# An LSTM mixture behind attention: VectorE's cells and choices ahead of the second group's chain

## The chip, the cores and the metric

The kernel runs on the 8 cores of one Trainium2 chip. Each core has a matrix engine (TensorE, in rows PE, its weight loads PEld), a vector engine (VectorE, DVE), an activation engine (ScalarE, ACT), GpSimd (POOL) and SyncE (SP). They run independently and wait for one another by semaphores; each does its own instructions in the order in which the program writes them. No core needs another's data. The time of a run is device microseconds of the slowest core.

## The reference

```python
h = tokens(x); h = concat([h, txt], axis=1)            # 4 x 709 x 128
h = h + attention_block(layernorm(h))                  # 8 heads, relative bias, layer norm, MLP with GELU, layer norm
h = h + experts(layernorm(h))

def experts(x):                                        # x: 4 steps x 709 tokens x 128
    logits = x @ router_w + router_b                   # 8 experts, the best 2 of each token and step
    top_vals, top_idx = top_k(logits, 2); rw = softmax(top_vals)
    mask[k, e] = top_idx[k] == e
    for k in 2, e in 8:                                # an LSTM over the 4 steps, input 0 where the token did not choose e
        i, f, g, o = split((mask[k, e] * x_t) @ Wi[e] + h @ Wh[e] + b[e])
        c = sigmoid(f) * c + sigmoid(i) * tanh(g); h = sigmoid(o) * tanh(c); y = h @ Wo[e] + bo[e]
    return sum over k, e of mask * rw * y
```

The four images of the batch are the four steps of the LSTM. A token's state in an expert depends on which of the earlier steps it chose that expert in.

## The kernel before

Each core computes 90 tokens of its own (NQ), for all four images; keys and values of the 709 tokens are computed by every core. The program has two phases, `front_phase` (tokens, attention) and `expert_phase`, parted by a meeting of all engines.

The four images are worked in two **groups** of two (0 and 1). After attention each group goes through a chain of small steps: `project`, `first_residual` and its norm, `turn_tokens`, the MLP (`mlp_inner`, `gelu`, `mlp_outer`), `second_residual`, `third_residual`, `third_norm`, `turn_tokens`, `route`, `choose_experts`, `choice_weights`, `lay_out_routes`, `turn_routes`, `keep_routes`. The means and variances of a norm come from VectorE (`norm_stats`), the reciprocal root from GpSimd (`norm_rstd`). The first group's chain is done in the first phase but for its end; the second group's is worked between the units of the expert phase.

`expert_phase` works 32 **units** (step st from 0 to 3, expert e from 0 to 7; unit u = 8 st + e). A unit is three or four gates of one expert: TensorE multiplies (`unit`: the recurrent product L1429 and the input product L1430), ScalarE takes sigmoid and tanh from PSUM (`gate_values`), GpSimd multiplies two gates (`inputs`, L1290), VectorE makes the cell (`forget`, `cell`), ScalarE its tanh (`tanh_c`), VectorE the hidden state (`hidden`, L1351). Units of step 0 have 91 columns (90 tokens and one zero input), those of steps 1 and 2 have 181 or 180, those of step 3 have 90. Where a later step's unit starts from a state that depends on the token's earlier choices, VectorE picks it by a mask: `choose1`, `choose2`, `choose3` (copies with a mask, L1335). Units 8 to 15 wait for `choose1`, units 16 to 23 for `choose2`, units 24 to 31 for `choose3`. GpSimd first fills the place of the other state (`fill1`, `fill2`). Masks and weights come from the routes, which TensorE spreads over the partitions (`spread0` for steps 0 and 1, `spread1` for steps 2 and 3, L1453) and ScalarE copies out (`read_spread0`, `read_spread1`). An `output` (L1447) multiplies weighted hidden states some slots after their unit.

The order of the work is written out by hand. On each engine a loop runs over **slots** u, and statements such as `if u == 7:` put a step of the second group into a slot; `due(u, 2, 3)` gives the experts whose unit of step 2 is three slots on. The place of a statement within a slot is its place on the engine.

`keep_busy` (L209) issues matmuls of 512 columns whose result nobody reads. Before, they stand at three places in the first phase only, the last of them six at its end.

## Time and profile before

| | |
|---|---|
| median of 3 runs | 195.53 us (194.09 to 196.51) |
| profiled execution | 195.06 us |
| span of its slowest core (core 7) | 193.0 us |
| spans of cores 0 to 7 | 188.3, 187.8, 192.2, 192.8, 191.8, 191.3, 188.8, 193.0 us |
| mean granted clock of cores 0 to 7 | 0.991, 1.000, 0.964, 0.965, 0.964, 0.982, 0.982, 0.965 |
| TensorE busy, core 7 | 170.0 us (88%) |
| VectorE, ScalarE, GpSimd busy | 124.8, 115.6, 76.3 us |

A share of busy time is a mean over the whole span. The granted clock is the share of TensorE's full clock (2.4 GHz) that it had; a stretch at 0.50 ran at 1.2 GHz. The profile's page and answers are of core 7 unless a core is named. In a row of the timeline, "x8" merges eight instructions, whose time is from the first one's start to the last one's end, and the brackets behind give the engine's idle time just before and what ended it. A matmul of f32 shows as two instructions.

### The profile page before, as it was taken

Reading aid. Unit: us, or ns where it says so; the run is one execution under the profiler, and the core shown is the slowest. Engines: PE = TensorE matmul, PEld = TensorE weight load, DVE = VectorE, ACT = ScalarE, POOL = GpSimd, SP = SyncE. Lnnn points to the kernel's source line nnn. Section 1 sums busy time; section 2 is a strip of 40 time slices with the busy share of each in tenths; the row PEclk is TensorE's granted clock in tenths of the full one; section 3 lists DMA queues with packets and bytes.
Section 4 is the critical chain, followed back from the end, with each engine's and each line's share of the span. In section 5 each row is a group of like instructions: output and inputs, shape, how many; then the busy total and the mean of one; then the engine's idle time right before and its main releaser. Section 6 shows DMA issues by size and latency. Waiting matters only on the chain. (4 is left out here: it accounts for less than half of the span.)

```text
span 193.0 us, 4465 instructions; the slowest of 8 cores (187.8 to 193.0 us)
## 1 busy us (share of the span) xinstructions
PE 170.0 (88%) x1521; PEld 147.1 (76%) x1521; DVE 124.8 (65%) x444; ACT 115.6 (60%) x314; POOL 76.3 (40%) x164
## 2 busy tenths in 40 slices
PE   7968779797799899999887599879799999999993
PEld 2767656676688798778766598769698888999991
DVE  5005966847774978895587604877858799955343
ACT  0200358497767578478725787656468778756561
POOL 0020867943510380241132504745436355334231
PEclk9999979999999999999999759999979999999999
DMA  6999924899950598910000000000000000000000
GB/s 165 235 314 285 275 71 110 185 228 209 196 103 7 151 211 321 295 54 0 3 0 0 5 0 2 0 0 3 0 0 3 2 13 0 3 0 10 3 0 21
DMA packets 7272, 16.81 MB, mean 87 GB/s; under 512 B 1746, under 2 KB 3426, under 8 KB 6994
## 3 DMA queue, kind: packets, MB, share of 16 engines
q1 hardware_dynamic: 6290, 14.11, 29.0%
q10 hardware_dynamic: 960, 2.43, 4.4%
q8 instruction: 12, 0.20, 0.5%
q14 instruction: 10, 0.08, 0.2%
HBM read 13.44 MB, written 0.18 MB: 71 GB/s over the span
## 5 line engine op out<-in xcount | busy, mean ns | idle before, releaser
L1231 ACT ACTIVATE e_gate<-ps,k_b 128x181 f32<-128x181 f32 (+3 forms) x120 | 39.0, 377 | 18.2 <-PE ps L1430 17.0
L1430 PE MATMUL ps<-k_n2T,k_Wi 128*128 128x90 f32 (+1 forms) x240 | 43.3, 277 | 0.0
L1430 PEld LDWEIGHTS ps<-k_n2T,k_Wi 128*128 128x128 f32 x240 | 39.7, 201 | 0.2
L1429 PE MATMUL ps<-e_start,k_Wh 128*128 128x181 f32 (+1 forms) x128 | 34.0, 348 | 2.6 <-DVE e_start L1335 2.6
L1290 POOL TENSOR_TENSOR e_ig<-e_gate 128x181 f32<-128x181 f32 (+2 forms) x24 | 11.3, 470 | 34.4 <-ACT e_gate L1231 34.4
L1429 PEld LDWEIGHTS ps<-e_start,k_Wh 128*128 128x128 f32 x128 | 19.8, 195 | 5.1 <-DVE e_start L1335 3.3
L673 ACT ACTIVATE f_logits<-f_logits,f_top 120x709 f32<-120x709 f32 x18 | 16.0, 887 | 10.7 <-DVE f_top L854 10.7
L1025 PE MATMUL ps<-f_kS,f_q_hi 128*120 128x512 f32 (+1 forms) x48 | 17.6, 366 | 1.0 <-DMA f_kS<-f_k_lo 1.0
L854 DVE CUSTOM_DVE_ANT_0 f_logits<-ps,f_bias 120x709 f32<-120x709 f32 x18 | 16.0, 894 | 3.6 <-issue 3.6
L1035 PE MATMUL ps<-k_ident,f_logits 120*128 120x120 f32 x108 | 14.8, 268 | 3.4 <-ACT f_shared L657 1.7
L921 PE MATMUL ps<-f_w_tok,f_shared 128*128 128x128 f32 (+5 forms) x120 | 14.8, 280 | 2.7 <-DMA f_shared<-in_patches 2.5
L921 PEld LDWEIGHTS ps<-f_w_tok,f_shared 128*128 128x128 f32 (+5 forms) x120 | 13.7, 166 | 4.4 <-DMA f_shared<-in_patches 3.2
L1035 PEld LDWEIGHTS ps<-k_ident,f_logits 120*128 120x128 f32 x108 | 11.6, 140 | 5.8 <-issue 2.4
L881 DVE COPY f_shared<-ps 128x360 f32<-128x360 f32 x24 | 12.7, 530 | 4.2 <-PE ps L1035 3.8
L582 ACT ACTIVATE k_Wi<-k_Wh,f_shift,f_rstd 128x128 f32<-128x128 f32 x16 | 6.6, 484 | 14.8 <-POOL f_shift L734 14.8
L1025 PE MATMUL ps<-f_kS,f_q_lo 128*120 128x512 f32 (+1 forms) x48 | 14.2, 331 | 0.0
L501 POOL TENSOR_TENSOR f_oT<-f_oT,f_inv 128x90 f32<-128x90 f32 x7 | 2.5, 364 | 27.2 <-DVE f_inv L887 27.1
L1447 PE MATMUL ps<-k_Wo,e_hs 128*90 128x128 f32 x64 | 12.3, 285 | 1.1 <-POOL e_hs L1299 1.0
L1429 PE MATMUL ps<-e_state,k_Wh 128*128 128x90 f32 x64 | 12.1, 271 | 0.0
L657 ACT ACTIVATE f_shared<-ps 128x360 f32<-128x360 f32 x24 | 11.2, 465 | 1.1 <-PE ps L1035 1.0
L801 DVE BATCH_NORM_STATS2 f_stats<-k_Wh 128x6 f32<-128x128 f32 x16 | 3.5, 281 | 12.8 <-DMA k_Wh<-in_text 12.8
L1351 DVE TENSOR_TENSOR e_state<-e_gate,e_tc 128x181 f32<-128x181 f32 (+1 forms) x16 | 7.5, 468 | 5.9 <-ACT e_tc L1238 5.4
(158 smaller groups left out, 370.6 us busy)
## 6 DMA issues: line engine op xcount, KB each, us to landing
k_Wi<-in_Wi SPq DMA_DIRECT2D x1, 2048.0 KB, 10.8
k_Wh<-in_Wh SPq DMA_DIRECT2D x1, 2048.0 KB, 16.8
f_bias<-in_bias SPq DMA_DIRECT2D x6, 332.3 KB, 9.0
f_shared<-in_patches ACTq DMA_DIRECT2D x3, 574.0 KB, 10.7
k_Wh<-in_text SPq DMA_DIRECT2D x4, 384.0 KB, 14.6
f_kS<-f_k_hi SPq DMA_DIRECT2D x8, 177.5 KB, 3.8
f_kS<-f_k_lo SPq DMA_DIRECT2D x8, 177.5 KB, 4.6
k_w_mlp<-in_w_mlp SPq DMA_DIRECT2D x2, 256.0 KB, 7.3
```

What stands on the lines that cost most here:

```text
L657: act.activation(probs_at(n, 0), turned_at(0), ACT.Copy).then_inc(S["turned_act"], 1)
L673: act.activation(logits_at(n)[:, 0:T], logits_at(n)[:, 0:T], ACT.Exp, bias=s["top"][:, n:n + 1], scale=-1.0).then_inc(S["exp_done"], 1)
L854: dve.tensor_tensor_reduce(logits_at(n)[:, 0:T], scores_at(n)[:, 0:T], s["bias"][:, n % RT, :], -1.0, HIGHEST, ALU.add, ALU.min, s["top"][ ...
L881: dve.tensor_copy(probs_at(n, 1), turned_at(1)).then_inc(S["turned_dve"], 1)
L921: return pe.matmul(tokens_psum(b, t)[0:m, :], patches[0:rows, b, k, first:first + m], w_tok[0:rows, k, :], start=k == 0, stop=k == PCH - 1)
L1025: ins = pe.matmul(scores_at(n)[:, x:y], q, s["kS"][:, g, b % RING, x:y], start=part == "q_hi", stop=part == "q_lo")
L1035: ins = pe.transpose(turned_at(half)[:, t, :], logits_at(n)[:, k0:k0 + P], keep["ident"][0:ROWS, 0:ROWS])
L1231: act.activation(gate(u, g), gate_psum(u, g), ACT.Tanh if g == GG else ACT.Sigmoid, bias=keep["b"][:, UNITS[u][1], g:g + 1]).then_inc(S["g ...
L1290: pool.tensor_tensor(s["ig"][:, rank(u) % 2, 0:WIDTH[st]], gate(u, IG), gate(u, GG), ALU.mult).then_inc(S["ig_ready"], 1)
L1429: pe.matmul(out, keep["Wh"][:, e, cols], begin(u, H), start=True, stop=False)
L1430: ins = pe.matmul(out[:, 0:x.shape[1]], keep["Wi"][:, e, cols], x, start=st == 0, stop=True)
L1447: ins = pe.matmul(y, s["hs"][:, e, st, :], keep["Wo"][:, e, :], start=False, stop=e == E - 1)
```

## The change

Four things are moved or added.

- VectorE: within a slot, `forget`, `cell`, `choose1`, `choose2` and `choose3` now come before the second group's `third_residual` (slot 7), `third_norm` (slot 8), `choose_experts` and `lay_out_routes`; the last two move from slots 10 and 11 to 11 and 12. On GpSimd the `norm_rstd` of `third_norm` goes to the end of slot 7.
- The rest of the second group's chain follows a slot later on TensorE (`turn_tokens`, `route`, `turn_routes` in slots 10, 11, 13) and on ScalarE (`keep_turned`, `choice_weights`, `keep_routes` in 11, 12, 13).
- `spread1`, `read_spread1` and `choose2` come two slots ahead of their unit instead of three.
- `keep_busy`: seven instead of six at the end of the first phase, one ahead of `route` of the first group, three in slot 1. In slot 2 the second group's `mlp_inner` and `gelu` go ahead of the first group's `turn_routes` and `keep_routes`.

```diff
-            keep_busy(pe, keep, ps[:, 2 * BANK:3 * BANK], 6)
+            keep_busy(pe, keep, ps[:, 2 * BANK:3 * BANK], 7)
...
         @block.scalar
...
-                if u == 10:
+                if u == 11:
                     keep_turned(act, keep, C, bank7, 1)
                 gate_values(u, 1)
                 if u == 2:
-                    keep_routes(act, keep, C, bank6, 0)
                     gelu(act, keep, c, C, bank7, 1, 0)
                     gelu(act, keep, c, C, bank4, 1, 1)
-                if u == 10:
+                    keep_routes(act, keep, C, bank6, 0)
+                if u == 12:
                     choice_weights(act, c, C, 1)
-                if u == 12:
+                if u == 13:
                     keep_routes(act, keep, C, bank7, 1)
...
-                for e in due(u, 2, 3):
+                for e in due(u, 2, 2):
                     read_spread1(e)
...
         @block.gpsimd
...
-                if u == 7:
-                    norm_rstd(pool, c, C, 5, NQ)
                 for e in due(u, 1, 3):
                     fill1(e)
...
                 for e in due(u, 2, 4):
                     fill2(e)
+                if u == 7:
+                    norm_rstd(pool, c, C, 5, NQ)
...
         @block.vector
...
-                if u == 7:
-                    third_residual(dve, keep, c, C, 1)
-                if u == 8:
-                    third_norm(dve, keep, c, C, 1)
-                if u == 10:
-                    choose_experts(dve, keep, c, C, bank7, 1)
-                if u == 11:
-                    lay_out_routes(dve, keep, c, C, 1)
                 if u in LATER:
                     forget(u)
                     cell(u)
                 for e in due(u, 1, 2):
                     choose1(e)
-                for e in due(u, 2, 3):
+                for e in due(u, 2, 2):
                     choose2(e)
                 for e in due(u, 2, -1):
                     choose3(e)
+                if u == 7:
+                    third_residual(dve, keep, c, C, 1)
+                if u == 8:
+                    third_norm(dve, keep, c, C, 1)
+                if u == 11:
+                    choose_experts(dve, keep, c, C, bank7, 1)
+                if u == 12:
+                    lay_out_routes(dve, keep, c, C, 1)
...
         @block.tensor
...
             turn_tokens(pe, keep, C, bank5, 0, c["n2"], 2, C["n2_turned"])
+            keep_busy(pe, keep, bank4, 1)
             route(pe, keep, C, bank6, 0)
...
                 if u == 1:
+                    keep_busy(pe, keep, bank4, 3)
                     turn_tokens(pe, keep, C, bank7, 1, c["x1n"], 3, C["x_turned"])
                 if u == 2:
-                    turn_routes(pe, keep, c, C, bank6, 0)
                     mlp_inner(pe, keep, c, C, bank7, 1, 0)
                     mlp_inner(pe, keep, c, C, bank4, 1, 1)
+                    turn_routes(pe, keep, c, C, bank6, 0)
...
-                if u == 9:
+                if u == 10:
                     turn_tokens(pe, keep, C, bank7, 1, c["n2"], 4, C["n2_turned"])
-                if u == 10:
+                if u == 11:
                     route(pe, keep, C, bank7, 1)
-                if u == 12:
+                if u == 13:
                     turn_routes(pe, keep, c, C, bank7, 1)
...
-                for e in due(u, 2, 3):
+                for e in due(u, 2, 2):
                     spread1(e)
```

TensorE at the start of the expert phase, from `turn_tokens` of the first group to the units 3 and 4 (L209 are the unread products, L192 is `mlp_inner`, L222 `turn_routes`):

```order
 L183 MATMUL ps<-k_ident,c_n 128x90 x2
+L209 MATMUL ps<-k_still 128x512
 L215 MATMUL ps<-k_router_w,k_n2T 90x8 x2
 L1430 MATMUL ps<-k_n2T,k_Wi 128x91 x6
+L209 MATMUL ps<-k_still 128x512 x3
 L183 MATMUL ps<-k_ident,c_x1n 128x90 x2
 L1430 MATMUL ps<-k_n2T,k_Wi 128x91 x3
+L192 MATMUL ps<-c_x1T,k_w_mlp 128x180 x4
 L222 MATMUL ps<-k_ident_b,c_rt 32x90 x2
-L192 MATMUL ps<-c_x1T,k_w_mlp 128x180 x4
 L1430 MATMUL ps<-k_n2T,k_Wi 128x91 x6
```

Four unread products are new, and the MLP's first products now stand ahead of the turned routes.

VectorE in slots 7 and 8 (L1335 is `choose1`, L304 to L112 are `third_residual`, L129 is `third_norm`):

```order
+L101 MEMSET e_spare 1x1
+L1335 COPY_PREDICATED e_start<-e_mask,e_start 128x2x90
 L304 SCALAR_TENSOR_TENSOR c_yn<-c_r,c_mom,k_rows 90x128 x2
 L309 SCALAR_TENSOR_TENSOR k_h<-c_yn,c_rstd,k_h0b 90x128 x2
 L108 BN_STATS c_stats<-k_h 90x6 x2
 L112 BN_AGGR c_mom<-c_stats 90x2 x2
-L101 MEMSET e_spare 1x1
-L1335 COPY_PREDICATED e_start<-e_mask,e_start 128x2x90
 L1351 TENSOR_TENSOR e_start<-e_gate,e_tc 128x91
```

The choice for unit 9 moves from behind `third_residual` to ahead of it.

VectorE at the end of `lay_out_routes` (L377 is its last instruction), before, where slot 11's cell and choice follow and then slot 12's:

```order
L381 TENSOR_TENSOR c_w<-c_w,c_rt 90x16
L377 CAST c_rt<-c_w 90x2x8
L1340 TENSOR_TENSOR e_fc<-e_start,e_gate 128x181
L1346 TENSOR_TENSOR e_state<-e_fc,e_ig 128x181
L101 MEMSET e_spare 1x1
L1335 COPY_PREDICATED e_start<-e_mask,e_start 128x2x90
```

and at its start in the changed kernel (L348 is its first instruction), where slot 12's hidden state, cell and choice stand ahead:

```order
L1351 TENSOR_TENSOR e_state<-e_gate,e_tc 128x181
L1340 TENSOR_TENSOR e_fc<-e_start,e_gate 128x181
L1346 TENSOR_TENSOR e_state<-e_fc,e_ig 128x181
L101 MEMSET e_spare 1x1
L1335 COPY_PREDICATED e_start<-e_mask,e_start 128x2x90
L348 CAST c_if<-c_i 90x16
L351 TENSOR_TENSOR c_chose<-k_iota,c_if 90x16 x2
```

The layout moves behind the cells and choices of slots 11 and 12.

## Rows read from the trace of the kernel before

**Rows 1.** Spans and mean granted clock of cores 1 and 7.

```profile
core 1: 187.8 us, clock 1.000
...
core 7: 193.0 us, clock 0.965
```

**Rows 2.** Busy time by stretch, core 7; PEclk is the third number from the end.

```profile
108.00:112.00 4.00, 2.82 (x11) 2.69 (x11) 1.34 (x5) 3.53 (x10) 2.19 (x4) 0.54 0.01 2
...
139.00:143.00 4.00, 4.00 (x19) 3.52 (x19) 1.38 (x6) 2.19 (x9) 1.70 (x4) 0.57 0.00 0
143.00:190.00 47.00, 46.16 (x370) 42.67 (x369) 33.88 (x109) 33.12 (x115) 19.33 (x44) 1.00 0.01 4
```

**Rows 3.** Timeline of core 7, TensorE: start, time (us), operation, idle time before.

```profile
102.39 1.08 PE L175 MATMUL ps<-k_w_out,k_att 128*90 128x128 f32 x8 [0.45 <-PEq L391]
...
109.18 0.33 PE L222 MATMUL ps<-k_ident_b,c_rt 90*32 90x90 bf16 x2 [1.52 <-DVE c_rt L377]
...
119.96 0.57 PE L1429 MATMUL ps<-e_start,k_Wh 128*128 128x181 f32 x2 [0.26 <-DVE e_start L1335]
...
127.70 0.57 PE L1429 MATMUL ps<-e_start,k_Wh 128*128 128x181 f32 x2 [0.98 <-DVE e_start L1335]
...
130.94 0.57 PE L1429 MATMUL ps<-e_start,k_Wh 128*128 128x181 f32 x2
...
137.01 0.38 PE L222 MATMUL ps<-k_ident_b,c_rt 90*32 90x90 bf16 x5 [0.78 <-DVE c_rt L377]
...
138.24 0.57 PE L1429 MATMUL ps<-e_start,k_Wh 128*128 128x181 f32 x2 [0.63 <-DVE e_start L1335]
```

**Rows 4.** Timeline of core 1, TensorE: start of the phase, unit 8, unit 13.

```profile
100.67 1.08 PE L175 MATMUL ps<-k_w_out,k_att 128*90 128x128 f32 x8 [0.45 <-PEq L391]
...
116.41 0.57 PE L1429 MATMUL ps<-e_start,k_Wh 128*128 128x181 f32 x2 [0.56 <-DVE e_start L1335]
...
134.70 0.57 PE L1429 MATMUL ps<-e_start,k_Wh 128*128 128x181 f32 x2 [0.63 <-DVE e_start L1335]
```

**Rows 5.** Timeline of core 7, last work of TensorE and VectorE in the first phase.

```profile
100.48 1.46 PE L209 MATMUL ps<-k_still 128*128 128x512 bf16 x6
...
101.79 0.27 DVE L503 TENSOR_SCALAR k_att<-f_oT,k_b_v 128x90 f32<-128x90 f32 x1
```

**Rows 6.** Timeline of core 1, ScalarE: the copy of the first group's routes.

```profile
107.75 0.31 ACT L255 ACTIVATE k_rtT<-ps 32x180 bf16<-32x180 f32 x1 [0.25 <-PE ps L222]
```

**Rows 7.** Timeline of core 7, VectorE: first and last instructions of `third_residual`.

```profile
120.75 0.75 DVE L304 SCALAR_TENSOR_TENSOR c_yn<-c_r,c_mom,k_rows 90x128 f32<-90x128 f32 x2
...
122.70 0.24 DVE L112 BATCH_NORM_AGGREGATE c_mom<-c_stats 90x2 f32<-90x6 f32 x2
```

**Rows 8.** Timeline of core 7, GpSimd: a fill, the root, unit 8's product.

```profile
120.68 0.33 POOL L1305 COPY e_start<-e_start 128x180 f32<-128x180 f32 x1
...
123.51 0.69 POOL L122 TENSOR_TENSOR c_rstd<-c_veps,c_minus_half 90x2 f32<-90x2 f32 x1
...
124.79 0.50 POOL L1290 TENSOR_TENSOR e_ig<-e_gate 128x181 f32<-128x181 f32 x1
```

**Rows 9.** Timeline of core 1, VectorE, slot 13: cell and choice.

```profile
138.06 0.41 DVE L1346 TENSOR_TENSOR e_state<-e_fc,e_ig 128x181 f32<-128x181 f32 x1
138.40 0.63 DVE L1335 COPY_PREDICATED e_start<-e_mask,e_start 128x180 f32<-128x180 uint16 x1
```

**Rows 10.** Timeline of core 7, VectorE: first and last instructions of `lay_out_routes`.

```profile
133.75 0.30 DVE L348 CAST c_if<-c_i 90x16 f32<-90x16 uint32 x1
...
136.69 0.27 DVE L377 CAST c_rt<-c_w 90x16 bf16<-90x16 f32 x1
```

**Rows 11.** Timeline of core 7: units 19 and 21 on TensorE, slot 19's choice on VectorE.

```profile
157.77 0.57 PE L1429 MATMUL ps<-e_start,k_Wh 128*128 128x180 f32 x2
163.51 0.57 PE L1429 MATMUL ps<-e_start,k_Wh 128*128 128x180 f32 x2
...
162.68 0.56 DVE L1335 COPY_PREDICATED e_start<-e_mask,e_state 128x360 f32<-128x360 uint16 x1
```

**Rows 12.** Busy time by stretch, core 0, columns as in rows 2.

```profile
116.00:120.00 4.00, 3.44 (x16) 3.17 (x16) 3.36 (x16) 2.57 (x13) 2.43 (x6) 0.65 0.01 2
```

## The prediction

> **What bounds the kernel now.** I read the cores first. The time is that of the slowest core, core 7, whose span is 193.0 us inside a profiled execution of 195.06 us (0.47 us under the median of the three runs shown, 195.53). Core 1 needs 187.8 us with a granted clock of 1.000 throughout its span [rows 1], so some 5 us between these cores is clock.
>
> Then the windows of core 7 [rows 2]: TensorE is granted 0.54 of full speed from 108 to 112 us, 0.57 from 139 to 143, and 1.00 after that, with 46.16 us busy of the last 47. From 143 us on TensorE is the bound and has no wait to give back. Whatever the change is worth lies between 102 and 143 us, in TensorE's waits and in the two falls of its clock from 2.4 to 1.2 GHz.
>
> Then TensorE's instructions in order of time [rows 3]. The expert phase starts at 102.39 us. A wait of 1.52 us for the first group's routes ends at 109.18, and the clock is already low there. Unit 8, the first with a real recurrent input, starts at 119.96; unit 10 at 127.70, after a wait of 0.98; unit 11 at 130.94. At 137.01 the second group's routes end a wait of 0.78, at 138.24 a state choice ends one of 0.63, and at 139 the clock falls again. The same stretch on core 1 [rows 4], at full clock, is the measure of what the waits alone cost: from its start to unit 8 it takes 116.41 - 100.67 = 15.74 us, against 119.96 - 102.39 = 17.57 on core 7.
>
> **The change, part by part.** A unit has a slot of its number on every engine.
>
> *The seventh unread product at the end of the first phase.* The six take 1.46 us from 100.48, so one is 0.24; VectorE's last work there ends at 101.79 + 0.27 = 102.06 [rows 5]. The phases are parted by a meeting of all engines. TensorE's end moves from 101.94 to 102.18, past VectorE's by 0.12. Bounds 0 and +0.24; I take **+0.1**.
>
> *Four unread products and the MLP ahead of the routes.* One product goes into the short wait for the router's operand; three (0.73 us) go into the wait for the first norm. The eight MLP products then run where TensorE stood idle for 1.52 us, and the routes come when they are there. ScalarE has its GELU table load no longer behind the copy of the routes, ahead of which it is idle for 0.25 us [rows 6]; the copy itself only moves behind the GELUs. I take the first fall of the clock to be gone, since it stood right behind these idle stretches and they are now filled: 17.57 becomes core 1's 15.74, less 0.25. That is **-2.1**. Bounds: 0 if the clock falls all the same and ScalarE still ends last, -2.4 if the wait ahead of unit 8 shrinks too. I take the value nearest to core 1's row, which is the same program.
>
> *VectorE: choices ahead of the second group, slots 7 to 9.* Before, `third_residual` (122.70 + 0.24 - 120.75 = 2.19 us [rows 7]) stood ahead of the choice that unit 9 waits for; now it stands behind it. The choice needs GpSimd's fill, which ends at 120.68 + 0.33, 1.05 us after unit 8 starts [rows 8]. With at most 0.63 for the choice [rows 9] `third_residual` starts 1.6 us after unit 8 and ends at 3.8. Unit 9 no longer waits. But GpSimd has the root that belongs to it (`norm_rstd`) now behind its other work in slot 7, and still ahead of unit 8's product of two gates. From the end of `third_residual` (122.94) to the root's end (123.51 + 0.69 = 124.20) are 1.26 us, the product takes 0.50 [rows 8], then VectorE adds the cell (0.41) and chooses (up to 0.63) [rows 9]: 3.8 + 1.26 + 0.50 + 0.41 + 0.4 to 0.63 = 6.4 to 6.6 us after unit 8 unit 10 may start. It started 7.74 us after it. I take 6.45: **-1.3**. Bounds -1.7 and -0.5, the latter if GpSimd and VectorE slow each other there. The turning of the tokens that lay in this wait now comes in slot 10; by the row of the turned routes (0.38) [rows 3] it adds **+0.3**. `third_norm`, now between a choice and the next slot, is covered by unit 10, which keeps TensorE busy for about 3 us.
>
> *The routes' layout, slots 11 to 13.* This term speaks against the change. Before, the layout was the first work of slot 11 but one: it began at 133.75 and ended at 136.69 + 0.27 = 136.96, 3.21 us [rows 10], and TensorE waited 0.78 for it. Now it stands in slot 12 behind the cell and the choice of that slot. On core 1 the choice of slot 13 ends at 138.40 + 0.63 = 139.03, 4.33 us after its unit starts at 134.70 [rows 4, 9]: that is when VectorE is through with a slot. So the layout ends 4.33 + 3.21 = 7.5 us after unit 12 starts. TensorE comes to the turning of the routes one slot later than before, after unit 13: one slot, a unit and an output after unit 12 starts, which from unit 11 took 137.01 - 0.78 - 130.94 = 5.3 us [rows 3]. The wait there is 2.2 us (bounds 1.7, if the choice is done in half the time, and 2.6). The two old waits, 0.78 and 0.63, go: **+0.8** in all. Queued behind the waiting turn on TensorE is unit 14, and with it everything to the end.
>
> *The second fall of the clock.* It came behind waits of 1.41 us in all; 2.2 us in one piece is no less. Four microseconds at 0.57 [rows 2] cost 4 x 0.43 = 1.7 us, and after 143 us no wait absorbs that. I leave it as it is: **0**, bounds -1.7 and +0.3. The Trainium skill's page "TensorE: Matmul & The Clock Gate", section "What's actually happening", says that the monitor behind the clock runs freely and is not reset when a kernel starts; by that, filling or moving a wait only changes which cores are caught. Cores 1 and 7 agree with it: the same program with the same waits fell on one and not on the other [rows 1, 2].
>
> *The second spread one slot later.* Its products move from slots 13 to 20 into 14 to 21, the same number; no time of its own. But a state choice of the third step then has two slots instead of three before its unit. On core 7 the one of slot 19 ends at 162.68 + 0.56, 5.47 us after the unit of its slot starts at 157.77; two slots take 163.51 - 157.77 = 5.74 [rows 11]. What covers it is 0.27 us. **0** as long as that holds.
>
> **Sum:** +0.1 - 2.1 - 1.3 + 0.3 + 0.8 = -2.2 us. 195.06 - 2.2 gives 192.8 us, 1.4% under the median of before.
>
> **The rivals.**
>
> *The second fall misses the slow cores* (chance 0.22). Then 1.7 us more come back: 191.1 us. For it: core 1 went through both waits at full clock [rows 1]. Against: one core of eight is enough, and the wait grows. By the page's rule of the free-running monitor it is a matter of phase, and with eight phases one is likely to fall badly.
>
> *The first fall moves instead of going* (0.18). Core 0 had full clock up to unit 8 and 0.65 from 116 to 120 us [rows 12], behind a wait that this change leaves. 4 x 0.35 = 1.4 us, of which some 0.4 lie in the wait ahead of unit 10: +1.0, 193.8 us.
>
> *Slower: the third step's choices come last* (0.10). If VectorE ends its slots later than now by more than the 0.27 us of cover, units 16 to 23 each wait for their choice. At 0.67 us later that is eight times 0.4 = 3.2 us, 196.0 us. It is worse than before from about 0.55 us on (eight times 0.28 makes up the 2.2). For it: VectorE's copies there take 0.56 each, and GpSimd copies beside them. Against: nothing is added to VectorE in these slots; the choices move one slot on.
>
> The rest, 0.50, is the forecast, itself good to about 0.9 us by the bounds of the terms.
>
> **The numbers.** The likeliest case gives 192.8 us. The range runs from 190.8, just beyond the case without a second fall, to 195.2, which takes in the moved first fall with the upper bounds of the two VectorE terms; the slower case and a tail below stay out. Over 2% (3.9 us, about what a measurement of this kernel can tell from no change) faster means under 191.6 us: most of the first rival and a little of the forecast, 0.25. Slower by over 2%, above 199.4, needs the third rival at twice its size: 0.05. Within 2%: 0.70.
>
> **What would show it.** In the profile of the changed kernel: full clock from 104 to 116 us on the slowest core and unit 8 about 15.5 us after the expert phase starts (first step right); no wait ahead of unit 9 and unit 10 some 6.4 us after unit 8 (second); one wait of about 2.2 us ahead of the turned routes behind unit 13, and none for a choice ahead of unit 13 or 14 (third); a clock of about half for some 3 to 4 us behind that (fourth); no waits of units 16 to 23 (last). If the wait for the routes is under 1 us, the clock holds there and the time falls to 191 or less, my reading of VectorE's order was wrong. If the clock still falls ahead of unit 4, the unread products do not do what I let them do, and the time stays near 195.

## The result, and the profile after

The changed kernel is slower: 198.01 us in the median of five runs (197.52 to 198.52) against 195.53 (194.09 to 196.52), ratio 1.0155 with the 95% interval 1.0097 to 1.0213. Measured again later, beside other kernels, it took 196.45 us in the median of 13 against 195.03 of 17. Over all 18 runs of it and all 60 of before the medians are 197.55 and 195.07, 1.3% apart (0.5 to 1.5% by drawing the runs anew). The ratios leave out, as disturbed, runs over 1.5% above a kernel's fastest; of the 13 later runs, which spread from 192.9 to 198.6 us (and one of 212.6), that left 4 and a ratio of 0.9986 (0.9930 to 1.0042), so the medians over all runs stand beside it.

| | before | after |
|---|---|---|
| profiled execution | 195.06 us | 198.01 us |
| span of the slowest core (core 7) | 193.0 us | 195.9 us |
| TensorE busy there | 170.0 us | 175.0 us |
| VectorE, ScalarE, GpSimd busy | 124.8, 115.6, 76.3 us | 123.7, 115.5, 76.7 us |

The work of the other engines is the same to about 1 us; TensorE is busy 5 us more, the five added unread products being 5 x 0.24 = 1.2 of it. The cores after (those of before are in the table above):

```profile
core 2: 190.0 us, clock 0.989
core 3: 189.9 us, clock 0.980
core 4: 194.6 us, clock 0.961
...
core 6: 194.6 us, clock 0.952
core 7: 195.9 us, clock 0.952
```

Cores 2 and 7 run the same program on data of their own, and 6 us lie between them. The next rows are the busy time of core 7 by stretch, columns as in [rows 2]: they answer to its fall at 108 to 112 us, its fall at 139 to 143 and its end.

```profile
104.00:117.00 13.00, 11.63 (x89) 9.60 (x87) 6.09 (x33) 11.28 (x35) 4.24 (x10) 1.00 0.01 2
119.40:122.50 3.10, 3.10 (x13) 3.10 (x13) 2.74 (x10) 1.42 (x6) 2.05 (x6) 0.50 0.00 0
139.90:149.80 9.90, 9.58 (x40) 8.80 (x41) 3.92 (x15) 3.99 (x12) 1.74 (x4) 0.50 0.00 0
150.00:190.00 40.00, 40.00 (x324) 36.95 (x324) 28.57 (x94) 28.27 (x98) 16.30 (x37) 1.00 0.02 4
```

The clock is full from 104 to 117 us: the first fall is gone from its old place. It falls for 3.4 us from 119.2 on, and from 139.7 it is at half for 10.2 us, three times as long as before. (The length of a low stretch is read here from the granted clock in steps of 0.1 us.) Through that stretch TensorE is busy 9.58 of 9.90 us, with 40 instructions, where core 3 fits 74 into the same stretch at full clock:

```profile
139.90:149.80 9.90, 9.90 (x74) 8.66 (x73) 6.96 (x19) 7.33 (x25) 4.39 (x9) 1.00 0.01 2
```

TensorE on core 7, to be held against [rows 3]:

```profile
101.62 1.67 PE L209 MATMUL ps<-k_still 128*128 128x512 bf16 x7
...
103.59 1.08 PE L175 MATMUL ps<-k_w_out,k_att 128*90 128x128 f32 x8 [0.30 <-PEq L391]
...
113.11 1.98 PE L200 MATMUL ps<-k_w_mlp,c_gel 128*90 128x128 f32 x16 [0.96 <-ACT c_gel L236]
...
118.94 0.71 PE L1429 MATMUL ps<-e_start,k_Wh 128*128 128x181 f32 x2 [0.55 <-DVE e_start L1335]
...
140.22 0.56 PE L222 MATMUL ps<-k_ident_b,c_rt 90*32 90x90 bf16 x5 [2.52 <-DVE c_rt L377]
140.71 0.97 PE L1429 MATMUL ps<-e_start,k_Wh 128*128 128x181 f32 x2
...
150.87 0.57 PE L1429 MATMUL ps<-e_start,k_Wh 128*128 128x180 f32 x2
```

And on core 3, whose clock is full in the expert phase until TensorE's work is done, as core 1's was before [rows 4]:

```profile
117.67 0.57 PE L1429 MATMUL ps<-e_start,k_Wh 128*128 128x181 f32 x2 [0.56 <-DVE e_start L1335]
124.79 0.58 PE L1429 MATMUL ps<-e_start,k_Wh 128*128 128x181 f32 x2 [1.38 <-DVE e_start L1335]
...
130.93 0.57 PE L1429 MATMUL ps<-e_start,k_Wh 128*128 128x181 f32 x2
...
138.75 0.38 PE L222 MATMUL ps<-k_ident_b,c_rt 90*32 90x90 bf16 x5 [2.53 <-DVE c_rt L377]
139.05 0.57 PE L1429 MATMUL ps<-e_start,k_Wh 128*128 128x181 f32 x2
...
144.81 0.57 PE L1429 MATMUL ps<-e_start,k_Wh 128*128 128x180 f32 x2
```

One wait of 2.5 us ahead of the turned routes stands where 0.78 and 0.63 stood [rows 3]. From the turned routes to unit 16 core 3 takes 144.81 - 138.75 = 6.06 us and core 7 takes 150.87 - 140.22 = 10.65. The difference, 4.6 us, is what the long fall costs. Core 3 waited as long and kept its clock.

A second measure helps with all the kernels below: the expert phase at full clock, from its start (L175) to the end of the span, on a core whose clock does not fall until TensorE's work is done. Before it is 187.8 - 100.67 = 87.13 us (core 1) [rows 1, 4]; after it is 87.5 (cores 0 and 2). With its falls, core 7 took 193.0 - 102.39 = 90.6 us before [rows 1, 3] and 195.9 - 103.59 = 92.3 after.

### The profile page after: what moved, and what is told of

The parts are those of the page before. It is cut to its first block and busy times, and to the rows that moved or that the text cites. A ratio compares the mean times of both kernels' runs of the same rounds, so it can differ in the third digit from the quotient of the medians.

```text
span 195.9 us, 4476 instructions; the slowest of 8 cores (189.9 to 195.9 us)
## 1 busy us (share of the span) xinstructions
PE 175.0 (89%) x1526; PEld 151.3 (77%) x1526; DVE 123.7 (63%) x444; ACT 115.5 (59%) x314; POOL 76.7 (39%) x164
## 5 line engine op out<-in xcount | busy, mean ns | idle before, releaser
L1430 PE MATMUL ps<-k_n2T,k_Wi 128*128 128x90 f32 (+1 forms) x240 | 43.8, 278 | 0.1
L1430 PEld LDWEIGHTS ps<-k_n2T,k_Wi 128*128 128x128 f32 x240 | 40.7, 204 | 0.6 <-ACT e_gate L1231 0.3
L1429 PE MATMUL ps<-e_start,k_Wh 128*128 128x181 f32 (+1 forms) x128 | 37.5, 378 | 0.6 <-DVE e_start L1335 0.6
L1429 PEld LDWEIGHTS ps<-e_start,k_Wh 128*128 128x128 f32 x128 | 22.0, 215 | 3.1 <-issue 1.7
L921 PEld LDWEIGHTS ps<-f_w_tok,f_shared 128*128 128x128 f32 (+5 forms) x120 | 16.0, 190 | 3.5 <-DMA f_w_tok<-in_tok_W 3.3
L921 PE MATMUL ps<-f_w_tok,f_shared 128*128 128x128 f32 (+5 forms) x120 | 16.3, 307 | 2.5 <-DMA f_shared<-in_patches 2.5
L582 ACT ACTIVATE k_Wi<-k_Wh,f_shift,f_rstd 128x128 f32<-128x128 f32 x16 | 6.6, 489 | 15.5 <-POOL f_shift L734 15.5
```

Source lines behind the costliest of these rows:

```text
L921: return pe.matmul(tokens_psum(b, t)[0:m, :], patches[0:rows, b, k, first:first + m], w_tok[0:rows, k, :], start=k == 0, stop=k == PCH - 1)
L1429: pe.matmul(out, keep["Wh"][:, e, cols], begin(u, H), start=True, stop=False)
L1430: ins = pe.matmul(out[:, 0:x.shape[1]], keep["Wi"][:, e, cols], x, start=st == 0, stop=True)
```

## The experiments

Theory A: the loss comes from the one long wait ahead of the turned routes and the clock behind it. Its rivals: the chain one slot later, the new order of slots 7 to 9, or the first part (unread products and MLP) is the cost.

**The first part alone** (the kernel before with the unread products and with the MLP ahead of the routes, its GELUs on ScalarE too; VectorE's order and the slots of the chain stay). Against the kernel before, on TensorE:

```diff
-            keep_busy(pe, keep, ps[:, 2 * BANK:3 * BANK], 6)
+            keep_busy(pe, keep, ps[:, 2 * BANK:3 * BANK], 7)
...
+            keep_busy(pe, keep, bank4, 1)
             route(pe, keep, C, bank6, 0)
...
                 if u == 1:
+                    keep_busy(pe, keep, bank4, 3)
...
                 if u == 2:
-                    turn_routes(pe, keep, c, C, bank6, 0)
                     mlp_inner(pe, keep, c, C, bank7, 1, 0)
                     mlp_inner(pe, keep, c, C, bank4, 1, 1)
+                    turn_routes(pe, keep, c, C, bank6, 0)
```

> The first part alone: the unread products and the MLP products ahead of the first group's routes; VectorE, GpSimd and the slots as before. Theory A (the loss comes from the long wait for the second group's routes in slot 13 and from the clock that stays low behind it): this part alone keeps its gain. Unit 8 some 15.4 us after the phase starts on every core, the waits of 0.78 and 0.63 us for routes and choice as before, the clock low once for about 3.4 us behind them: 193 us, 1 to 1.5% under the kernel before. Theory B (the unread products themselves cost more than they save, the clock falls anyway): no gain or a loss, 195 to 198 us.

Measured: median 194.21 us (192.59 to 195.95, 10 runs) against 194.99, ratio 1.0001 (0.9953 to 1.0048). The fall after 104 us is gone on all eight cores, and at full clock the phase is 86.7 us, 0.4 less. The gain of 1 to 1.5% that was expected did not come: the median is 0.8 us lower, which by the interval can't be told from no change. In the profiled execution, one of 192.59 us, the clock falls on cores 1 and 3 behind the old waits for the second routes (3.4 and 6.8 us); any of eight cores may set the time.

**The order alone** (the changed kernel without the first part). Against the changed kernel, the same lines the other way round, with `keep_routes` ahead of the GELUs:

```diff
                 if u == 2:
+                    keep_routes(act, keep, C, bank6, 0)
                     gelu(act, keep, c, C, bank7, 1, 0)
                     gelu(act, keep, c, C, bank4, 1, 1)
-                    keep_routes(act, keep, C, bank6, 0)
```

> The second part alone: VectorE's cells and choices ahead of the second group, its chain a slot later, the spread two slots ahead; no unread product added, the MLP products behind the routes as before. Theory A: the wait ahead of the turned routes in slot 13 is 2.5 us as in the changed kernel, the clock is low for 7 to 10 us from there, and the first fall at the start of the phase is back on most cores: 197.5 to 200 us. Theory B: with the unread products gone the loss is gone, 194 to 195.5 us.

Measured: median 197.32 us (195.56 to 199.25, 6 runs), ratio 1.0116 (1.0023 to 1.0210). The loss is in this half. At full clock (core 1) the phase is 87.9 us, 0.8 longer than before; the wait ahead of the turned routes is 2.52, and behind it cores 6 and 7 are at half clock for 10.2 and 6.8 us. The first fall is back on three cores (2, 5 and 7), not on most.

**The wait filled** (ten unread products ahead of the turned routes; the `wait_ge` makes TensorE wait until the PSUM bank that they overwrite has been read).

```diff
                 if u == 13:
+                    pe.wait_ge(S["spread0_read"], E - 1)
+                    keep_busy(pe, keep, bank5, 10)
                     turn_routes(pe, keep, c, C, bank7, 1)
```

> The changed kernel with ten unread products (about 2.4 us at full clock) ahead of the turned routes of the second group in slot 13, where TensorE waits 2.5 us. Nothing is done sooner; only the wait is filled. Theory A: the clock does not fall there on any core, units 14 to 16 run in 2.9 us each, and the slowest core loses the 4 to 5 us that the low clock costs: 193 to 194 us. Theory C (the wait itself and the later work cost the time, the clock is a sign of it): 197.5 to 198.5 us as the changed kernel.

Measured: median 193.65 us (10 runs), ratio 0.9943 (0.9894 to 0.9993). TensorE on core 0, and busy time behind it:

```profile
135.25 2.32 PE L209 MATMUL ps<-k_still 128*128 128x512 bf16 x10
137.94 0.38 PE L222 MATMUL ps<-k_ident_b,c_rt 90*32 90x90 bf16 x5 [0.38 <-DVE c_rt L377]
```

```profile
138.00:148.00 10.00, 10.00 (x76) 8.69 (x77) 7.58 (x22) 7.29 (x24) 4.39 (x9) 1.00 0.01 2
```

The turned routes come no sooner: 137.94 is 21.07 us after unit 8 (116.87), as on core 3 of the changed kernel (138.75 - 117.67 = 21.08). What TensorE waits for comes no sooner and the phase at full clock stays at 87.5 us, yet no core's clock falls from 130 us to the end of TensorE's work, and about 2% of the time is gone (ratio 0.9943 where the changed kernel had 1.0155). The clock behind the wait is the loss; theory A holds.

**Half the filling** (five unread products in place of ten).

```diff
+                    pe.wait_ge(S["spread0_read"], E - 1)
+                    keep_busy(pe, keep, bank5, 5)
                     turn_routes(pe, keep, c, C, bank7, 1)
```

> The changed kernel with five unread products (1.2 us) ahead of the second group's turned routes, half of the ten that took the loss back. The wait there shrinks from 2.5 to about 1.3 us. Theory A (the clock's fall depends on how long TensorE is empty in one piece): the 10 us stretches at half clock are gone, short ones of 3.4 us are left on some cores, ratio 0.995 to 1.005. Rival C (any wait of over 1 us there drops the clock as long as the work behind it is as thin as this): stretches of 6 to 10 us are left on several cores, ratio 1.008 to 1.015.

Measured: median 193.89 us (8 runs), ratio 0.9924 (0.9891 to 0.9956), better than theory A's figure. A wait is left (core 1):

```profile
134.98 1.24 PE L209 MATMUL ps<-k_still 128*128 128x512 bf16 x5
137.68 0.38 PE L222 MATMUL ps<-k_ident_b,c_rt 90*32 90x90 bf16 x5 [1.45 <-DVE c_rt L377]
```

No core's clock falls behind it. So 1.45 us behind dense products cost nothing where 0.78 and 0.63 us, behind the kernel's own products, brought a fall on five of eight cores before. How long TensorE waits is then not the whole of it. That what it did just before counts as well fits these runs but is not shown: in the next one 1.30 and 0.54 us behind the kernel's own products brought a fall on one core only.

**VectorE's routes back ahead of the cell** (and on ScalarE `choice_weights` in slot 11 again).

```diff
+                if u == 11:
+                    choose_experts(dve, keep, c, C, bank7, 1)
+                if u == 12:
+                    lay_out_routes(dve, keep, c, C, 1)
                 if u in LATER:
                     forget(u)
                     cell(u)
...
-                if u == 11:
-                    choose_experts(dve, keep, c, C, bank7, 1)
-                if u == 12:
-                    lay_out_routes(dve, keep, c, C, 1)
```

> The changed kernel with one part undone: the second group's choice of experts (slot 11) and layout of the routes (slot 12) stand ahead of the cell and the state choice of their slot again, as in the kernel before, and ScalarE's weights for it come in slot 11; all else as changed, the chain one slot later included. Theory A (the cost is the one long wait of 2.5 us ahead of the turned routes, and the clock that it drops for up to 10 us): the wait is split into two short ones again, about 0.8 ahead of the turned routes and 0.6 ahead of a state choice, no core shows a low stretch of 10 us behind them, and the time is 193 to 195.5, ratio 0.990 to 1.000. Rival B (that chain one slot later, or the new order of slots 7 to 9, is the cost): the time stays at 197 to 198.5, ratio 1.01 to 1.018.

Measured: median 193.54 us (9 runs), ratio 0.9926 (0.9886 to 0.9967). Core 1:

```profile
135.48 0.38 PE L222 MATMUL ps<-k_ident_b,c_rt 90*32 90x90 bf16 x5 [1.30 <-DVE c_rt L377]
136.40 0.58 PE L1429 MATMUL ps<-e_start,k_Wh 128*128 128x181 f32 x2 [0.54 <-DVE e_start L1335]
```

The one wait is two again, 1.30 and 0.54 where I had said 0.8 and 0.6. At full clock the phase is 86.9 us, and only core 6 falls behind them, for 3.4 us. The chain stays a slot later and slots 7 to 9 keep the new order, so these two are not the cost: the place of the second group's choice and layout on VectorE is.

**The turned routes one slot later** (`turn_routes` and `keep_routes` of the second group in slot 14).

```diff
-                if u == 13:
+                if u == 14:
                     keep_routes(act, keep, C, bank7, 1)
...
-                if u == 13:
+                if u == 14:
                     turn_routes(pe, keep, c, C, bank7, 1)
```

> The changed kernel with the turning of the second group's routes on TensorE and their copy on ScalarE in slot 14 instead of 13. Theory A: the wait of 2.5 us goes, unit 14 runs in it; the first spread of slot 14 then waits about 0.8 us for ScalarE's copy; the clock falls on few cores and briefly: 191 to 193.5 us. Theory C: the wait only moves into slot 14 and the choices for units 16 and 17 come late, 196 to 198 us.

Measured: median 198.37 us (5 runs), ratio 1.0192 (1.0107 to 1.0276). This missed. TensorE on core 0, then ScalarE:

```profile
141.17 0.38 PE L222 MATMUL ps<-k_ident_b,c_rt 90*32 90x90 bf16 x5 [0.40 <-DVE c_rt L377]
143.48 0.70 PE L1453 MATMUL ps<-k_rtT,k_pick 32*128 32x180 bf16 x3 [1.94 <-ACT k_rtT L255]
```

```profile
142.32 0.70 ACT L1231 ACTIVATE e_gate<-ps,k_b 128x181 f32<-128x181 f32 x2
142.91 0.52 ACT L255 ACTIVATE k_rtT<-ps 32x450 bf16<-32x450 f32 x1
```

The wait only went one row down the list. The first `spread1` stands in the same slot, right behind the turned routes, and needs ScalarE's copy of them, which stands behind unit 14's gates. 0.40 and 1.94 us took the place of 2.53, and five cores (0, 1, 3, 4, 6) are at half clock for 10.2 us. I had counted the slack of the routes and not that of their first reader.

**GpSimd's root behind unit 8's product** (`norm_rstd` of the third norm behind `inputs` in slot 8, not at the end of slot 7). This one is for a term of the prediction that came out half: unit 10 waited 1.4 us. In the changed kernel, VectorE and GpSimd of core 3 in slots 7 and 8:

```profile
119.15 0.80 DVE L304 SCALAR_TENSOR_TENSOR c_yn<-c_r,c_mom,k_rows 90x128 f32<-90x128 f32 x2
...
121.14 0.24 DVE L112 BATCH_NORM_AGGREGATE c_mom<-c_stats 90x2 f32<-90x6 f32 x2
...
123.18 1.15 DVE L1346 TENSOR_TENSOR e_state<-e_fc,e_ig 128x181 f32<-128x181 f32 x1 [1.40 <-POOL e_ig L1290]
124.26 0.48 DVE L1335 COPY_PREDICATED e_start<-e_mask,e_start 128x180 f32<-128x180 uint16 x1
```

```profile
121.91 0.70 POOL L122 TENSOR_TENSOR c_rstd<-c_veps,c_minus_half 90x2 f32<-90x2 f32 x1
122.58 0.50 POOL L1290 TENSOR_TENSOR e_ig<-e_gate 128x181 f32<-128x181 f32 x1
123.03 0.33 POOL L1305 COPY e_start<-e_start 128x180 f32<-128x180 f32 x1
123.32 0.34 POOL L1299 TENSOR_TENSOR e_hs<-e_start,e_w 128x90 f32<-128x90 f32 x1
123.63 0.50 POOL L1290 TENSOR_TENSOR e_ig<-e_gate 128x181 f32<-128x181 f32 x1
```

```diff
                 if u < U:
                     inputs(u)
+                if u == 8:
+                    norm_rstd(pool, c, C, 5, NQ)
...
-                if u == 7:
-                    norm_rstd(pool, c, C, 5, NQ)
```

> The changed kernel with one step of GpSimd moved: the root for the third norm (1.14 us) comes behind unit 8's product of two gates, not ahead of it. In the changed kernel that root, and a cell on VectorE that takes 1.15 us beside GpSimd's copies where the forecast took 0.41, set unit 10's wait of 1.4 us. Theory A: unit 8's product starts 1.1 us sooner, the cell is free of the copies behind the root, unit 10's wait goes to 0 to 0.3 us, and the wait ahead of the turned routes stays at 2.5, so the long stretches at half clock stay; the time is 196 to 197.5, ratio 1.003 to 1.011. Rival: the cell is slow for another reason, unit 10 still waits 0.7 us or more, ratio 1.012 to 1.018.

Measured: median 195.65 us (194.20 to 196.69, 6 runs) against 195.03, 1.003 by the medians, without an interval. TensorE, VectorE and GpSimd of core 1:

```profile
123.74 0.57 PE L1429 MATMUL ps<-e_start,k_Wh 128*128 128x181 f32 x2
```

```profile
122.67 0.35 DVE L1346 TENSOR_TENSOR e_state<-e_fc,e_ig 128x181 f32<-128x181 f32 x1
```

```profile
120.55 0.49 POOL L1290 TENSOR_TENSOR e_ig<-e_gate 128x181 f32<-128x181 f32 x1
```

Unit 10 starts without a wait, 5.68 us after unit 8 (118.06). The cell takes 0.35 us where no copy of GpSimd lies beside it, only the small root; in the changed kernel it took 1.15, until GpSimd was through with three instructions behind the product. The Trainium skill's page "SBUF — State Buffer", section "SBUF: two separate sides", says that VectorE and GpSimd share a pair of ports under an exclusive lock, which a GpSimd operation, or a VectorE operation with two SBUF inputs such as the cell, holds for its whole instruction if it starts first. The rows agree in that the cell was held up beside GpSimd, and for longer than one of its instructions (0.33 and 0.34 us, then 0.50); that GpSimd was held up they do not show. At full clock the phase is 86.4 us here, 1.1 less than the changed kernel's. The wait of 2.52 us ahead of the turned routes stays, and seven of eight cores fall behind it, five for 3.4 us and cores 3 and 7 for 10.2 and 6.8: of 1.1 us gained, 0.8 is seen between the medians of this and of the changed kernel measured beside it.

**The changed kernel again**, without an edit.

> The changed kernel as it is, once more beside the kernel before, for a second interval and a second profile: ratio 1.010 to 1.020. On the cores that end last the clock is at half for about 10 us behind the wait of 2.5 us ahead of the turned routes; a core without that stretch and without one in the first phase ends within 189 us.

Its medians are told above. Behind the wait of 2.53 us cores 3 and 7 are at half clock for 10.2 us, cores 0 and 2 for 6.8, and cores 1, 4, 5 and 6 not at all; the slowest are 7 (194.0) and 2 (193.9). The stretch of 10 us came on the slowest core, as expected; core 2 ended as late with 6.8 us there and 3.4 us from 124.2 on. The ratio missed, being 1.007 by the medians where 1.010 to 1.020 was expected. How many of the eight cores fall, and how far, differs from run to run.

**All waits filled, from either side.** From the changed kernel: unread products ahead of the MLP's outer products (3), unit 8 (2), unit 10 (5) and the turned routes (11).

```diff
                 if u == 4:
+                    pe.wait_ge(C["n2T_ready"], 1)
+                    keep_busy(pe, keep, bank5, 3)
                     mlp_outer(pe, keep, c, C, bank7, 1)
...
                 if u == 13:
+                    pe.wait_ge(S["spread0_read"], E - 1)
+                    keep_busy(pe, keep, bank5, 11)
                     turn_routes(pe, keep, c, C, bank7, 1)
...
+                if u == 7:
+                    pe.wait_ge(S["spread0_read"], 2)
+                    keep_busy(pe, keep, bank6, 2)
+                if u == 9:
+                    pe.wait_ge(S["spread0_read"], 4)
+                    keep_busy(pe, keep, bank6, 5)
```

> The changed kernel with unread products in every wait of TensorE in the expert phase: three ahead of the MLP's outer products (wait of 0.96 us), two ahead of unit 8 (0.55), five ahead of unit 10 (1.4), eleven ahead of the second group's turned routes (2.5). If what TensorE waits costs mainly by the clock behind it: no core's clock falls between the expert phase's start and the end of TensorE's work, each wait keeps its end, and the time is 192 to 193.5, ratio 0.985 to 0.992. If the unread products delay the work behind them or other engines: over 194, ratio 0.995 or more.

Measured: median 193.16 us (9 runs), ratio 0.9892 (0.9846 to 0.9939); no fall in the expert phase on any core. From the kernel before with the first part, in the same manner: 3 ahead of the MLP's outer products, 2, 3 and 4 at the ends of slots 7, 8 and 9, 3 ahead of the turned routes (there in slot 12) and 2 behind them:

```diff
                 if u == 12:
+                    pe.wait_ge(S["spread0_read"], E - 1)
+                    keep_busy(pe, keep, bank5, 3)
                     turn_routes(pe, keep, c, C, bank7, 1)
```

> The kernel before with the change's first part alone (unread products and MLP ahead of the first routes) and unread products in all waits that are left: three ahead of the MLP's outer products, two ahead of unit 8, three ahead of unit 9 (0.76 us), four ahead of unit 10 (0.99), three ahead of the second group's turned routes (0.77), two ahead of unit 13 (0.63). VectorE's order is that of before, whose waits are shorter in sum than the changed one's in the slots 11 to 14 and longer in the slots 8 and 9. If the clock's falls were what this part's own run could not show a gain for: no fall in the expert phase on any core and 191.5 to 193 us, ratio 0.980 to 0.990. If the falls in the expert phase are not what sets the slowest core: 194, ratio 0.995 to 1.003.

Measured: median 192.09 us (6 runs), ratio 0.9839 (0.9799 to 0.9879). Its phase at full clock is 86.8 us against 87.5: with the falls gone from both, VectorE's old order is the better one by 0.7 us.

**The parts that paid, together.** The changed kernel with VectorE's routes ahead of the cell and GpSimd's root behind unit 8's product (both diffs above; ScalarE's `choice_weights` go to slot 11 with the former, as there), and unread products in what waits are left: 3, 2 and 2 in slots 4, 7 and 9, 5 ahead of the turned routes, and 2 ahead of unit 14:

```diff
+                if u == 13:
+                    keep_busy(pe, keep, bank5, 2)
```

> All that paid, put together on the changed kernel: VectorE's choice of experts and layout of the routes ahead of the cell again, the root behind unit 8's product, and unread products in what waits are left (three ahead of the MLP's outer products, two ahead of unit 8, two ahead of unit 10, five ahead of the second group's turned routes, two ahead of unit 14). If each part keeps its worth: no fall of the clock in the expert phase on any core, no wait ahead of unit 10, 191 to 192, ratio 0.978 to 0.986. If the slowest core is then set by the first phase's falls: about that of the best so far, ratio 0.982 to 0.988.

> The best so far again on the same chip as the others of this call, to set it against the combination: ratio 0.980 to 0.988.

Measured: 191.76 us (191.37 to 192.03, 6 runs), ratio 0.9860 (0.9817 to 0.9902), and for the second, the kernel of the paragraph above, 192.21 us, ratio 0.9882 (0.9840 to 0.9924). The combination beats both the kernel before and the changed one; against the other the difference is within the intervals, and its ratio lies in both of the ranges that were expected for its two cases, so it does not tell them apart. TensorE's filled waits on core 3:

```profile
108.59 0.81 PE L209 MATMUL ps<-k_still 128*128 128x512 bf16 x3
109.71 1.98 PE L200 MATMUL ps<-k_w_mlp,c_gel 128*90 128x128 f32 x16 [0.32 <-ACT c_gel L236]
115.40 0.60 PE L209 MATMUL ps<-k_still 128*128 128x512 bf16 x2 [0.41 <-ACT e_mask L1245]
...
133.01 1.24 PE L209 MATMUL ps<-k_still 128*128 128x512 bf16 x5
134.48 0.38 PE L222 MATMUL ps<-k_ident_b,c_rt 90*32 90x90 bf16 x5 [0.22 <-DVE c_rt L377]
134.79 0.61 PE L209 MATMUL ps<-k_still 128*128 128x512 bf16 x2
```

Its expert phase takes 86.0 us and no core falls in it. That is 1.1 us less than before at full clock; the rest of the 3.3 us between the medians fits the falls that are gone, which no run parts further.

## Why the prediction was wrong

The forecast was 192.8 us; the profiled execution took 198.01. On core 7 the expert phase grew by 92.3 - 90.6 = 1.7 us where the sum had it shrink by 2.3 (2.2 with the 0.1 ahead of the phase). Point by point:

- **The seventh unread product** was priced +0.1. From the row of the unread products' start (101.62) to the phase's start (103.59) are 1.97 us, against 102.39 - 100.48 = 1.91 before [rows 3, 5]: +0.06. The phase started 1.2 us later in this execution all the same; its start differs from core to core and run to run (101.7 to 103.6 over the cores here), and the sum had nothing for that.
- **The first part** came out as said on the path of core 7. Unit 8 starts 118.94 - 103.59 = 15.35 us after the phase, forecast some 15.5, at full clock. The rival in which that fall moves behind unit 8's wait came true on cores 4, 6 and 7 (0.50 from 119.4 to 122.5). It cost 0.2 us, not 1.0, since unit 10 has to wait in any case: from unit 8 to the turned routes core 7 takes 21.28 us and core 3 takes 21.08. On cores 1 and 5 a fall of the same length came behind unit 10's wait, where no wait of the next slots takes it up; on core 1, with no other in the phase, it cost 89.2 - 87.5 = 1.7 us. As a gain of the kernel's time the -2.1 is not shown: alone, the part has the ratio 1.0001 and a median 0.8 us lower.
- **Slots 7 to 9** were mis-sized: -1.3 forecast, measured 7.12 - 7.74 = -0.62 (unit 8 to unit 10 on core 3 now and on core 7 before [rows 3]). Unit 9 has no wait, as said. `third_residual` started 1.48 us after unit 8 (forecast 1.6), the root ended 1.23 us after it (1.26), the product took 0.50. The cell was priced at 0.41 by a row without GpSimd beside it [rows 9], and took 1.15. The bound of -0.5, which named the two engines slowing each other, held it.
- **The routes' layout** was the right mechanism, a little short: a wait of 2.53 us, forecast 2.2, bound 2.6. On core 3 unit 12 starts at 130.93; TensorE is ready for the routes 5.3 us later, as said, and the layout starts 4.0 us later, sooner than the 4.33 said, but takes 3.76 us and not 3.21. VectorE, core 3, the end of the choice and the layout's first and last instructions:

```profile
134.54 0.50 DVE L1335 COPY_PREDICATED e_start<-e_mask,e_start 128x180 f32<-128x180 uint16 x1
...
134.94 0.45 DVE L348 CAST c_if<-c_i 90x16 f32<-90x16 uint32 x1
...
138.53 0.17 DVE L377 CAST c_rt<-c_w 90x16 bf16<-90x16 f32 x1
```

- **The second fall is the step that failed.** The prediction said that 2.2 us in one piece is no less than 1.41 in two, and then priced the fall behind it as the same, 0, with +0.3 as the worst. From unit 13 to unit 16 core 7 took 148.48 - 138.24 = 10.24 us before and core 1 took 143.33 - 134.70 = 8.63, so the old fall cost 1.6 us, as priced (unit 16 on core 7, then on core 1; unit 13 in [rows 3, 4]):

```profile
148.48 0.57 PE L1429 MATMUL ps<-e_start,k_Wh 128*128 128x180 f32 x2
```

```profile
143.33 0.57 PE L1429 MATMUL ps<-e_start,k_Wh 128*128 128x180 f32 x2
```

The new one cost 4.6, so this term was +3.0. Its bounds were drawn from one fall of one length. The filled wait shows that this is the loss: same routes at the same time, no fall, 2% less. The prediction also held that filling or moving a wait only changes which cores are caught; with the wait filled, by ten products or by five, none of the eight was caught behind it. Behind the same wait of 2.5 us four of eight cores fell in either profile of the changed kernel, 4 to 7 in the first and 0, 2, 3 and 7 in the second. That fits what the Trainium skill's page "TensorE: Matmul & The Clock Gate", section "What's actually happening", says of the monitor behind the clock, that it runs freely and is not reset when a kernel starts. With some of eight cores caught in both profiles, 15 of the 18 runs of the changed kernel took longer than 195.07 us, the median of before.
- **The second spread** had no wait behind it in units 16 to 23, as said: the rival that forecast a slower kernel by the third step's choices did not come, and the kernel is slower by another way.

The first two lines together were forecast at -2.0 and are worth -0.4 (the first part's own run at full clock) - 1.8 (the fall of 17.57 - 15.74) + 0.2 = -2.0. The order was forecast at -0.2 and costs +0.8 at full clock (the run of the order alone), which -0.62 for slots 7 to 9, the +0.3 forecast for the tokens' turning and 2.53 - 1.41 = +1.12 for the wait add up to: of the difference, 0.7 is the cell beside GpSimd and 0.3 the longer wait. The second fall adds 3.0. Together 4.0 us, which is the whole of the profile's 1.7 + 2.3.

What the sum would have needed was in the trace before. On core 7 the fall around the wait of 1.52 us lasted 6.8 us (0.50 from 108.3 to 115.1) and the one behind 0.78 and 0.63 lasted 3.4 (139.1 to 142.5), so falls of two lengths stood there, the longer by the longer wait, and the bound upwards should have been taken from it at least. Even that would have been short: 6.8 us at half clock lose 3.4 us, an estimate of +1.8 over the old fall's 1.6, where +3.0 came.

## What to carry to other kernels

Price a wait of the matrix engine twice: once as time on the path, and once as what the clock does behind it, with a bound no lower than the longest fall in the trace (here 6.8 us stood in it, and 10.2 came) and the slowest of all cores as the one that pays. A wait that can't be moved can be filled: unread products in it took back 2% here without making anything come sooner, and half of them were enough. When a wait is moved, follow the data to its next reader as well, since the wait may only change its name.

## What the runs showed of the hardware

- The clock's low stretches in the expert phase, up to the end of TensorE's work, came in three lengths: about 3.4, 6.8 and 10.2 us. Behind the turned routes of the second group the 10.2 us came only in kernels that waited 2.3 us or more there (2.53 in one piece, or 0.40 and 1.94). The kernel before, with 0.78 and 0.63, had 3.4 us on five cores. Why the clock stays low for 10 us while TensorE is busy almost without a gap, as at 139.9 to 149.8 on core 7, and then returns, was not settled. The length went with when the fall began: in the five profiles with such waits all twelve stretches of 10.2 us began inside the last of the wait or within 0.1 us of its end (core 7: 139.7, in the wait that ended at 140.22), and the twelve that began later lasted 3.4 or 6.8 us. In the kernel with the root moved one core's fall began inside the wait, and that one lasted 10.2 us.
- A wait of 1.45 us right behind 1.24 us of dense unread products dropped the clock on no core of one profile, while shorter ones behind the kernel's own products did (five cores before, two with the first part alone, one with VectorE's routes back).
- A VectorE operation on two tensors, 0.35 us beside nothing of GpSimd but its small root, took 1.15 us beside three instructions of GpSimd; the routes' layout, 17 small instructions, took 3.76 instead of 3.21 us.
